# A Mamba-2 chunk loop: decay sums in two one-pass parts, convolution taps one by one, softplus between taps

### Which function is being tuned?

```python
zxbcdt = u @ in_proj_w.T
z, xBC, dt = jnp.split(zxbcdt, [256, 256 + 512], axis=-1)
xBC = silu(depthwise_conv(xBC, conv_w, taps=4) + conv_b)      # causal
xs, Bm, Cm = jnp.split(xBC, [256, 256 + 128], axis=-1)
dt = jax.nn.softplus(dt + dt_bias)                            # 4 heads
a = dt * -jnp.exp(A_log)
a_cs = jnp.cumsum(a, axis=-1)                                 # within a chunk
diff = a_cs[..., :, None] - a_cs[..., None, :]
Lm = jnp.exp(jnp.where(mask, diff, 0.0)) * mask               # decay, per head
Y_diag = jnp.einsum('bcln,bcsn,bhcls,bcshp->bclhp', Cm, Bm, Lm, xd)
# states carried from chunk to chunk, Y_off, then
y = rmsnorm((y + D * xh) * silu(z), gnorm_w)
return res + y @ out_proj_w.T
```

### What does the change do?

Decay sums: the roles of the two triangles are exchanged, so that TensorE's stationary operand is the constant `after`, and the moving one is `upto` scaled by the log decays. The log decay is split in two parts: its rounding to the one-pass matmul type F32R, and the rest. GpSimd scales the triangle by the first part for all four heads at once (as before, with other operands), ScalarE by the second, head by head. TensorE then does two matmuls of 512 columns each, in place of four float32 ones of 128 columns. One GpSimd instruction makes the F32R copy of `after`.

Taps: in the chunk loop tap 1 of a unit stays after `mix`, tap 2 comes after the state and the gated output of the last chunk, tap 3 at the end of the chunk. Softplus: its steps, and two new ones for the split, are put in pairs between the nine taps of the units 2, 4 and 5.

```diff
# GpSimd
+                pool.wait_ge(m_w, 16 * 15)
+                pool.tensor_tensor(after_r[:], after[:], zeros[:], ALU.add).then_inc(m_pad, 1)
...
                     if i == 0:
-                        pool.wait_ge(m_dec, 1)
+                        pool.wait_ge(m_sp, 17)
                     past(pool, m_df, i - 1)
-                    pool.tensor_tensor(seg[:, i % 2, :, :], after[:].unsqueeze(1).to_broadcast([P, SHEADS, P]),
-                                       log_decay[:, T, :].unsqueeze(2).to_broadcast([P, SHEADS, P]), ALU.mult).then_inc(m_ua, 1)
+                    pool.tensor_tensor(seg[:, i % 2, 0, :, :], upto[:].unsqueeze(1).to_broadcast([P, SHEADS, P]),
+                                       decay_parts[:, 0, T, :].bitcast(F32).unsqueeze(2).to_broadcast([P, SHEADS, P]), ALU.mult).then_inc(m_ua, 1)
# VectorE: softplus(), linked, becomes softplus_step(n), n = 0 ... 17
+                dve.wait_ge(m_sp, n)
...
+                elif n == 16:
+                    ins = dve.tensor_copy(decay_parts[:, 0, :, :], log_decay[:])
+                else:
+                    ins = dve.tensor_tensor(decay_parts[:, 1, :, :], log_decay[:], decay_parts[:, 0, :, :].bitcast(F32), ALU.subtract)
+                ins.then_inc(m_sp, 1)
...
-                for u in range(CONV * BATCH):
-                    if u in units:
-                        convolve(u)
-                    if u == 0:
-                        softplus_in()
-                    if u == 1:
-                        softplus()
+                for u in [v for v in units if v < CONV * BATCH]:
                     for w in range(1, TAPS):
+                        tap(u, w)
+                        if u == 0 and w == TAPS - 1:
+                            softplus_in()
+                        if 2 <= u < 6:
+                            n = 2 * ((TAPS - 1) * (units.index(u) - 2) + w - 1)
+                            softplus_step(n)
+                            softplus_step(n + 1)
...
                     if i < TILES:
                         chunk_a(i)
-                    if i < CONV * BATCH:
-                        if CONV * BATCH + i in units:
-                            convolve(CONV * BATCH + i)
+                    later_tap(i, 1)
                     if i >= TILES:
                         of_tiles(i)
                     if 1 <= i <= TILES:
                         chunk_b(i - 1)
+                    later_tap(i, 2)
                     if i >= 4:
                         chunk_d(i - 4)
                     if 3 <= i < TILES + 3:
                         chunk_c(i - 3)
+                    later_tap(i, 3)
# ScalarE
+                def low_segments(i):
+                    T = chunk_tile(i)
+                    if i == 0:
+                        act.wait_ge(m_sp, 18)
+                    past(act, m_df, i - 1)
+                    for h in range(SHEADS):
+                        ins = act.activation(seg[:, i % 2, 1, h, :], upto[:], ACT.Copy, scale=decay_parts[:, 1, T, h:h + 1].bitcast(F32))
+                    ins.then_inc(m_ub, 1)
...
                 act.wait_ge(m_bc, 1)
+                low_segments(0)
                 act.activation(grown[:].rearrange("p a t h -> p (a t h)"), bank[7][:, 0:2 * TILES * SHEADS], ACT.Exp).then_inc(m_E, 1)
...
                         act.activation(decay[:, r, :, :].rearrange("p h n -> p (h n)"), bank[2], ACT.Exp).then_inc(m_L, 1)
+                        if i + 1 < TILES:
+                            low_segments(i + 1)
# TensorE
-                pe.wait_ge(m_dec, 1)
+                pe.wait_ge(m_sp, 16)
...
-                    for h in range(SHEADS):
-                        ins = pe.matmul(bank[2][:, h * P:(h + 1) * P], seg[:, i % 2, h, :], upto[:], start=True, stop=True)
-                    ins.then_inc(m_df, 1)
+                    if i == 0:
+                        pe.wait_ge(m_pad, 2)
+                    pe.matmul(bank[2], after_r[:], seg[:, i % 2, 0, :, :].rearrange("p h n -> p (h n)"), start=True, stop=False)
+                    pe.wait_ge(m_ub, i + 1)
+                    pe.matmul(bank[2], after_r[:], seg[:, i % 2, 1, :, :].rearrange("p h n -> p (h n)"), start=False,
+                              stop=True).then_inc(m_df, 1)
```

More of the change, by code:

```diff
@@ L193, in bass_hybrid @@
         un = gate[:, 0, :].rearrange("p (t d) -> p t d", t=TILES)
-        seg = sb("seg", [P, 2, SHEADS, P])
+        seg = sb("seg", [P, 2, 2, SHEADS, P], F32R)
         decay = sb("decay", [P, 2, SHEADS, P])
+        after_r = sb("after_r", [P, P], F32R)
+        decay_parts = sb("decay_parts", [P, 2, TILES, SHEADS], F32R)
         grown = sb("grown", [P, 2, TILES, SHEADS])
@@ L303, in bass_hybrid @@
         m_de = sem("m_de")
-        m_dec = sem("m_dec")
         m_ua = sem("m_ua")
+        m_ub = sem("m_ub")
         m_tp = sem("m_tp")
@@ L313, in bass_hybrid @@
         m_tap = sem("m_tap")
+        m_mid = sem("m_mid")
+        m_sp = sem("m_sp")
         m_fr = sem("m_fr")
@@ L997, in softplus_in, with softplus_step @@
                 dve.scalar_tensor_tensor(q, v, -1.0, v, ALU.mult, ALU.min).then_inc(m_dt, 1)
-            def softplus():
+            def softplus_step(n):
                 v, e, z, z2, p, q = (sp_tmp[:, i, :] for i in range(6))
[L1002 to L1014, removed]
+                if n == 0:
+                    dve.wait_ge(m_de, 1)
+                    dve.tensor_scalar(z2, e, 2.0, None, ALU.add).then_inc(m_sp, 1)
+                    return
+                dve.wait_ge(m_sp, n)
+                if n == 1:
+                    ins = dve.reciprocal(p, z2)
+                elif n == 2:
+                    ins = dve.tensor_tensor(z, e, p, ALU.mult)
+                elif n == 3:
+                    ins = dve.tensor_tensor(z2, z, z, ALU.mult)
+                elif n == 4:
+                    ins = dve.tensor_scalar(p, z2, 1.0 / 17, None, ALU.mult)
+                elif n < 12:
+                    ins = dve.scalar_tensor_tensor(p, p, 1.0 / (25 - 2 * n), z2, ALU.add, ALU.mult)
+                elif n == 12:
+                    ins = dve.scalar_tensor_tensor(q, p, 1.0, z, ALU.add, ALU.mult)
+                elif n == 13:
+                    ins = dve.tensor_scalar(q, q, 2.0, None, ALU.mult)
+                elif n == 14:
+                    ins = dve.scalar_tensor_tensor(dt[:].rearrange("p t h -> p (t h)"), v, 0.0, q, ALU.max, ALU.add)
+                elif n == 15:
+                    ins = dve.tensor_tensor(log_decay[:], dt[:], neg_a[:].unsqueeze(1).to_broadcast([P, TILES, SHEADS]), ALU.mult)
+                elif n == 16:
[3 more added lines that the diff above has]
+                ins.then_inc(m_sp, 1)
@@ L1047, in state_space, with tap, later_tap @@
                 link(dve.tensor_scalar(neg_a[:], neg_a[:], -1.0, None, ALU.mult))
-                def convolve(u):
+                def tap(u, w):
                     h, b, c = convolved(u)
-                    dve.wait_ge(m_tap, units.index(u) + 1)
-                    for w in range(1, TAPS):
[L1054 to L1058, removed]
-                for u in range(CONV * BATCH):
-                    if u in units:
-                        convolve(u)
-                    if u == 0:
-                        softplus_in()
-                    if u == 1:
-                        softplus()
+                    n = units.index(u)
+                    if w == 1:
+                        dve.wait_ge(m_tap, n + 1)
+                    else:
+                        dve.wait_ge(m_mid, (TAPS - 2) * n + w - 1)
+                    ins = dve.scalar_tensor_tensor(conv_out(u), before_conv[:, c, b, h * HALF + w:h * HALF + w + HALF],
+                                                   conv_w[:, c, w:w + 1], conv_out(u), ALU.mult, ALU.add)
+                    ins.then_inc(m_mid if w < TAPS - 1 else m_conv, 1)
+                def later_tap(i, w):
+                    if i < CONV * BATCH and CONV * BATCH + i in units:
+                        tap(CONV * BATCH + i, w)
+                for u in [v for v in units if v < CONV * BATCH]:
+                    for w in range(1, TAPS):
+                        tap(u, w)
[5 more added lines that the diff above has]
+                            softplus_step(n + 1)
                 def chunk_a(i):
```

### What did one profiled run look like?

One profiled execution on the slowest core, in us unless ns is written; L12 is line 12 of the kernel. 1 busy time (PEld: TensorE's weight loads), 2 busy tenths in 40 slices (PEclk: granted clock), 3 DMA queues, 4 the chain that ended last, 5 costly groups with the idle time before them and its releaser, 6 DMA issues.

```text
span 782.8 us, 13863 instructions
## 1 busy us (share of the span) xinstructions
PE 675.1 (86%) x5348; PEld 369.2 (47%) x5348; DVE 577.4 (74%) x1095; ACT 419.0 (54%) x781; POOL 199.4 (25%) x241
## 2 busy tenths in 40 slices
PE   5398999999999999999968889937889799887991
PEld 3143333333333333333324666724357697365781
DVE  3689999999999999899416953338676889794332
ACT  1135988888888888888963211215655432411210
POOL 4334300000000000000100451542134577045252
PEclk9699999999999999999997999977999999999896
DMA  4220232222233357620000113020000000012204
GB/s 124 48 34 2 40 68 51 49 52 52 52 55 56 55 78 81 72 30 10 3 1 0 39 53 88 29 75 2 0 0 2 0 2 1 1 42 60 77 33 126
DMA packets 43001, 32.13 MB, mean 41 GB/s; under 512 B 10476, under 2 KB 38168, under 8 KB 42936
## 3 DMA queue, kind: packets, MB, share of 16 engines
q1 hardware_dynamic: 38360, 25.53, 18.3%
q0 software_dynamic: 2368, 4.41, 1.6%
q10 hardware_dynamic: 2208, 1.31, 0.6%
HBM read 12.74 MB, written 9.86 MB: 29 GB/s over the span
## 4 chain that ended last, share of the span: by engine, by line
PE 52%; DVE 18%; issue 8%; POOL 7%; DMA 6%; ACT 6%; SPq 2%; ACTq 0%; POOLq 0%; DVEq 0%
PE obank L1538 15%; PE ebank L1522 8%; PE mbank L1499 7%; POOL y_dram L702 5%; DVE before L925 4%; PE tbank L1522 4%; DVE xbc L1054 3%; DVE before L923 2%; ACT probs L1263 2%; PE mbank L1683 2%; DVE negmax L822 1%; DMA ks<-halves 1%; ACT o_sb L1271 1%; PE mbank L1550 1%; PE mbank L1778 1%
## 5 line engine op out<-in xcount | busy, mean ns | idle before, releaser
L822 DVE TENSOR_REDUCE negmax<-mbank 128x2 f32<-128x1024 f32 x256 | 311.4, 1225 | 23.3 <-PE mbank L1499 21.5
L1263 ACT ACTIVATE probs<-ebank 128x512 f32<-128x512 f32 x325 | 185.6, 597 | 42.8 <-PE ebank L1522 18.7
L1538 PE MATMUL obank<-probs,values 128*32 128x256 f32 x2048 | 163.4, 391 | 7.1 <-ACT o_sb L1271 5.3
L1522 PE MATMUL ebank<-qs,ks 64*128 64x512 f32 x325 | 123.4, 497 | 1.4 <-DMA qs<-maxrows 1.2
L1499 PE MATMUL mbank<-ks,qs 62*128 62x512 f32 x512 | 107.9, 406 | 15.4 <-DMA ks<-halves 13.5
L1263 ACT ACTIVATE probs<-tbank 128x512 f32<-128x512 f32 x170 | 101.5, 597 | 12.1 <-PE ebank L1522 4.9
L1538 PEld LDWEIGHTS obank<-probs,values 128*32 128x32 f32 x2048 | 40.8, 108 | 96.3 <-issue 57.5
L1522 PE MATMUL tbank<-qs,ks 64*128 64x512 f32 x170 | 84.4, 497 | 0.0
L1522 PEld LDWEIGHTS ebank<-qs,ks 64*128 64x128 f32 x325 | 45.6, 183 | 62.4 <-ACT probs L1263 52.4
L1499 PEld LDWEIGHTS mbank<-ks,qs 62*128 62x128 f32 x512 | 50.4, 187 | 28.1 <-issue 15.9
L666 POOL TENSOR_TENSOR x<-x,att 128x128 f32<-128x128 f32 x16 | 7.3, 458 | 213.6 <-DVE att L844 213.6
(11 more groups left out here) (259 smaller groups left out, 998.0 us busy)
## 6 DMA issues: line engine op xcount, KB each, us to landing
w<-in_L_ffn_W_dram SPq DMA_DIRECT2D x16, 256.0 KB, 4.5
qs<-halves SPq DMA_DIRECT2D x62, 64.0 KB
ks<-halves SPq DMA_DIRECT2D x62, 64.0 KB
sorted_dram<-zeros SPq DMA_DIRECT2D x2, 1120.0 KB, 13.2
y_dram<-y_sb SPq DMA_DIRECT2D x8, 256.0 KB, 2.4
gathered<-y_dram SPq DMA_DIRECT2D x8, 256.0 KB, 3.9
sorted_x<-sorted_dram SPq DMA_DIRECT2D x14, 129.0 KB, 2.4
x<-in_L_attn_a_x_dram SPq DMA_DIRECT2D x2, 512.0 KB, 5.7
```

The costliest lines, as they stand in the source:

```text
L822: dve.tensor_reduce(negmax[:, p % 2, :, h, i], mbank[:, max_item(m) % 2, :].rearrange("p (u n) -> p u n", u=2), AX.X, ALU.max, negate=True ...
L1263: act.activation(probs[:, s % PROB_RING, e % 2, e % 4 // 2 * HALF:(e % 4 // 2 + 1) * HALF], bank_of(item), ACT.Exp, scale=ATT_SCALE).then_ ...
L1522: pe.matmul(bank_of(item), ks[k, slot, i * P:(i + 1) * P], qs[k, slot, h * HALF:(h + 1) * HALF], start=True, stop=True).then_inc(s_efill, 1)
L1538: ins = pe.matmul(bank[6][q:q + VCOLS, first:first + HALF // 2], values_flat[:, v:v + VCOLS], probs[:, s % PROB_RING, u, h * HALF + first: ...
```

### How long did it take before?

| | us |
|---|---|
| median of 3 runs | 782.07 (781.39 to 783.65) |
| the profiled execution, its own time | 785.01 |
| its span in the profile | 782.8 |
| TensorE busy, matmuls | 675.1 (86%) |
| VectorE busy | 577.4 (74%) |
| ScalarE busy | 419.0 (54%) |
| GpSimd busy | 199.4 (25%) |

### What was expected?

TensorE was taken to bound the first four chunks, VectorE the next, TensorE the last with VectorE close behind. Terms in us: 1.5 + 2 (sums) + 1.5 (softplus) + 4 (taps) - 5 (copies) = 4 off, so 778.0, range 773.5 to 783.0.

### What happened to the run time?

Run time stayed within half a per cent, down by 0.43%.

| | kernel before | changed kernel | ratio (95%) |
|---|---|---|---|
| first series, 20 runs each | 782.67 us | 777.86 us (774.98 to 785.58) | 0.9957 (0.994 to 0.9973) |
| second series, 11 and 6 runs | 784.24 us | 777.37 us (776.26 to 779.68) | 0.9919 (0.99 to 0.9937) |

The changed kernel is faster, by 0.4% in one series and 0.8% in the other; the two series differ mainly in the kernel before. The ratios are estimates over all runs of a series; the medians alone give 0.9939 and 0.9912. The forecast was 778.0 us. The traced execution of the changed kernel took 781.10 us (span 779.0), which is longer than its median.

A forecast was written before the change was run, and what follows sets the result against it.

The forecast's parts named there:

- Single taps: Chunk loop's middle: y_dx and gating product come before the last two taps, shortening ScalarE's wait before decay; 4 us gained.
- One-pass decay sums: TensorE, two one-pass matmuls a chunk save 0.47 us: 1.5 us over the last seven chunks, 2 us in early ones.
- ScalarE's copies: Four scaled copies a chunk, 1.3 us, ahead of first decay's table load, early projection evictions, chunk 8 activations; 5 us lost.
- Softplus between taps: VectorE's convolution taps hide the semaphore latency of softplus steps, 1.78 us for seven; about 1.5 us gained.
- The way to a slower kernel: All ScalarE copies in chunks 0 to 8 on the chain (11.7 us), taps giving nothing: 788.7 us; slower given 0.15.

### Why was the prediction right in its sum, and where its terms were wrong?

The main cause of the gain is the place of the later convolution taps: two of a unit's three now stand behind the state and the gated output, and not ahead of them. With that part alone the kernel took 777.61 us where the kernel before took 784.24 us; with the whole change it took 777.37 us in the same series; with the three taps put back together and all the rest of the change in place it took 782.72 us, a ratio of 0.9996 (0.9971 to 1.0021) to the kernel before. The other parts together come to nothing that was measured.

- Single taps, forecast 4 us: the mechanism was right but not whole, the size somewhat too small. Put back together they cost about 5 us by the medians (782.72 against 777.37 and 777.86 us in other series); alone they give 6.6 us by the medians, 4.4 to 7.5 by the interval of the ratio. The forecast named only ScalarE's wait for the gated product. The traces showed a second one: TensorE waited up to 2.45 us for `y_dx`, which frees the bank it writes next and stood behind all three taps. With single taps VectorE is busy for 5.85 of the 5.94 us of a chunk, and chunks 4 to 7 take 22.08 us against 24.71 to 26.31. Part of that is TensorE's clock, which the forecast left out: behind a 2.45 us wait it was granted 0.59 in the kernel before, and with the single taps alone 1.00 in all four chunks.
- One-pass decay sums, forecast 3.5 us (1.5 in the last chunks, 2 in the early ones): about right. With ScalarE's copies left out the kernel took 774.77 us, with float32 sums 777.65 us in the same series: 2.9 us. Late in the loop the period fell from 4.43 to 4.15 us, 0.28 us a chunk where 0.22 was forecast, and no further, since VectorE bounds next. The Trainium skill, page "FP8 and Floating Point Precision", section "TensorE Precision Notes", says that true float32 takes four passes; the traces agree in kind with fewer passes taking less time: the sums and transposes of a chunk fell from 1.22 to 0.79 us at full clock, with two passes over 512 columns in place of four float32 matmuls of 128.
- ScalarE's copies, forecast 5 us lost: the length was right (1.27 us a chunk) and so were the places, the first four chunks and chunk 8, but the size was too large. Without them the kernel was 2.6 to 3.1 us faster than the changed kernel's medians, and 3.8 us faster than the kernel with softplus in one piece in the same series. In the first four chunks TensorE's idle time for projection evictions rose from 6.4 to 10.8 us and fell to 6.0 without the copies; the four chunks took 31.6 to 31.8 us with the copies (31.0 with softplus put back in one piece, where the clock did not fall there) and 29.4 without. In chunk 8 TensorE's wait for ScalarE's activation is 2.10 us with the copies and 1.29 without. In the later chunks but this one no cost is seen: beside the kernel with softplus in one piece, 22.06 us with and 22.07 without in chunks 4 to 7, 20.71 and 20.73 in chunks 10 to 14. So the sums and the copies come to nothing together, where the forecast had a loss of 1.5 us.
- Softplus between taps, forecast 1.5 us: this step failed. The forecast counted the latency that interleaving hides and not what VectorE would do in that time before. In one piece softplus filled the wait for ScalarE's first tap of the third unit; moved behind it, VectorE idles 1.22 us there. The 18 taps took 19.57 us in the changed kernel, 19.49 before, and 20.10 with softplus put back in one piece and its two new steps kept: 0.5 us hidden, about the price of those two steps. Not even that reached the loop, which began 23.34 us after the first tap in that run and 23.58 to 23.61 us in the changed kernel. The whole kernel took 778.54 us there, which is within the noise of the changed kernel's 777.37 and 777.86 us but does not settle a difference of 1 us.
- The way to a slower kernel, all copies on the chain for 11.7 us and taps that give nothing: neither condition came about. The copies cost about 3 us.

Softplus was put too high by about 1.5 us, the copies by about 2, and the taps too low. These errors partly offset each other and left a sum of 4 us, where 3.4 us (0.43%) and 6.3 us (0.81%) were measured in two series by the ratios, 4.8 and 6.9 by the medians. That the sum came out is in part luck.

What stays open: the layer's time in the three traces of the changed kernel, 122.0 to 122.1 us, is hardly under that of the three traces of the kernel before, 121.1 to 124.2 us. All three were executions slower than the kernel's median, and each had TensorE at the low clock in chunks 7 and 9. Where its quicker executions save was not traced; the clock has a share in it, as the five quickest of its first 20 (774.98 to 776.74 us) had a mean granted clock of 0.954, and the six above 781 us one of 0.940 to 0.946. The single taps alone saved 2.5 to 5.7 us inside the layer by the traces, and in chunks 4 to 7 by themselves 2.6 to 4.2 us. What is left of the 6.6 us is not placed: outside the layer the traces of all kernels took 654.5 to 660.6 us, and differed by 6 us between kernels with the same code there.

### What carries over to other kernels?

Where one engine does a long side job in a loop, put its pieces behind the operations that free a bank or feed another engine, and not ahead of them; that alone was worth 0.8% here, from places moved and nothing removed. Before latency is hidden by moving a serial chain, look at what the chain fills where it stands: a gap that it covers comes back as a wait. And price the helper work of a cheaper matmul on the engine that does it: 2.9 us gained on TensorE were paid back on ScalarE.

### What was not expected of the hardware?

TensorE's granted clock fell inside a tuned loop after waits of 1.69 us in each of three chunks in a row, and stood at 0.57, mostly the lower of its two levels (1.2 GHz), for the 3.97 us that followed. In all three traces of the changed kernel that happened at the same chunk, and chunks 4 to 7 took 23.73 us. With softplus put back in one piece the same loop code had as long a low stretch one chunk earlier, after the second such wait; TensorE's next wait then shrank from 1.69 to 0.20 us, and the four chunks took 22.06 us. So what the low stretch cost these chunks hung on the wait behind it. With the single taps alone, waits of 1.27, 1.45 and 1.43 us at the same place brought no fall at all. A comparison of single traces at this size, 0.4%, would have put the gain at the wrong place.
